# Small products in TensorE's waits, and a new order of VectorE's work, where cross attention meets the feed-forward part

## The chip, the cores and the metric

One core of a Trainium2 chip. The metric is the device time of one launch in microseconds (us).

## The reference

One decoder layer on x (8 batches of 224 rows, 512 wide) with a context of 8 x 750 rows: a masked attention without softmax, a cross attention, and a gated feed-forward part with weights rounded to three values and activations rounded to 8 bits.

```python
x = x + attn(layernorm(x), ...)
x = x + xattn(layernorm(x), ctx, w_q, w_kv, w_proj, w_rel)   # 16 heads of 32, softmax, linear bias
x = x + ffn(layernorm(x), w_gate, w_up, w_down)

def act_quant(x):
    scale = 127.0 / clip(max(abs(x), axis=-1, keepdims=True), 1e-5)
    return clip(round(x * scale), -128, 127) / scale
def bitlinear(x, w):
    return einsum('bsi,oi->bso', act_quant(x), weight_quant(w))
def ffn(x, w_gate, w_up, w_down):                            # 512 -> 2048 -> 512
    gate = silu(bitlinear(x, w_gate))
    return bitlinear(gate * bitlinear(x, w_up), w_down)
```

## The kernel before

The three parts run one after the other, and each starts inside the end of the part ahead. Cross attention goes through 8 batches of 4 slots (4 heads each), and each slot through 16 beats; a beat holds logits and exponentials of this slot, largest logits of the next slot (TensorE writes them, VectorE reduces them), sums over keys on GpSimd, and projections as filler. In the last batch there is little filler left: slots 2 and 3 have none. Slots are numbered 0 to 31 over all batches. At the end of a slot its largest values are turned by TensorE and copied by ScalarE before the next slot's logits start. The feed-forward part works on 14 tiles of 128 rows, four chunks of 512 inner columns each; while TensorE makes gate and up of tile i+1, the other engines round the hidden values of tile i, a DMA transposes them, and TensorE makes the down product. The loop over the tiles 1 to 11 is a hardware loop.

Of the kernel before, what the change touches and what calls it, by code (L numbers as in the profile page):

```python
# [15 lines left out]
P = 128  # L16
# [8 lines left out]
DMA = 16  # L25
# [924 lines left out]
def ternary_ffn(nc, sems, ctx, places, x2, x2_stored, inner, turned, w_deq, out):  # L950
# [59 lines left out]
    x_stats, x_meanvar, x_veps, x_rstd, xn_ready = (sem(n) for n in ("x_stats", "x_meanvar", "x_veps", "x_rstd", "xn_ready"))  # L1010
    x_big_ready, x_amax_ready, x_inv_ready, x_scale_ready, xm_ready, xq_ready = (
        sem(n) for n in ("x_big_ready", "x_amax_ready", "x_inv_ready", "x_scale_ready", "xm_ready", "xq_ready"))
    xq_turned, xq_T_ready = sem("xq_turned"), sem("xq_T_ready")
    deq_ready, gu_full, gate_ready, h_ready = sem("deq_ready"), sem("gu_full"), sem("gate_ready"), sem("h_ready")
    h_big_ready, h_max_ready, h_amax_ready, h_inv_ready, h_scale_ready = (
        sem(n) for n in ("h_big_ready", "h_max_ready", "h_amax_ready", "h_inv_ready", "h_scale_ready"))
    hm_ready, hq_ready, h_turned, hq_T_ready = sem("hm_ready"), sem("hq_ready"), sem("h_turned"), sem("hq_T_ready")
    hq_turned = [sem("hq_turned0"), sem("hq_turned1")]
# [10 lines left out]
    def sync(sp):  # L1029
# [10 lines left out]
        def turn_hidden(i):  # L1040

            for half in range(2):
                cs = slice(half * NC // 2, (half + 1) * NC // 2)
                sp.wait_ge(hq_ready, 2 * i + half + 1)
                if half == 0:
                    wait_count(sp, y_full, i)
                sp.dma_start_transpose(hq_T[:, half * HALF:(half + 1) * HALF],
                                       hq[:, cs].rearrange("p a c -> p (a c)")).then_inc(hq_turned[half], DMA)
# [9 lines left out]
        def rest():  # L1058
            sp.wait_ge(x2_stored, (x2.shape[0] - 1) * DMA)
            sp.wait_ge(*places["context_read"])  # L1060
            load_x(2)
            load_residual(0)
            for i in range(TILES - 1):
                if i + 3 == WHOLE:
                    sp.wait_ge(x2_stored, x2.shape[0] * DMA)
                if i + 3 < TILES:
                    load_x(i + 3)
                if i > 0:
                    load_residual(i)
                turn_hidden(i)  # L1070
            load_residual(TILES - 1)
# [3 lines left out]
    def gpsimd(pool):  # L1075
# [12 lines left out]
        def round_x(i):  # L1088
# [4 lines left out]
            pool.wait_ge(xm_ready, i + 1)  # L1093

        def store(i):
            pool.wait_ge(y_ready, i + 1)
            pool.dma_start(out_rows[i], y[:]).then_inc(stored, DMA)
# [5 lines left out]
        def rest(store_outputs):  # L1103
            normalised(2)
            round_x(2)
            normalised(3)
            store_outputs()
            store(0)
            with pool.Fori(1, TILES - 3) as i:
                round_x(i + 2)  # L1110
                normalised(i + 3)
                store(i)
            round_x(LAST)
            store(TILES - 3)
            store(TILES - 2)
            store(TILES - 1)
            pool.wait_ge(stored, TILES * DMA)
# [3 lines left out]
    def scalar(act):  # L1121
# [4 lines left out]
        def silu(i, c):  # L1126
            act.wait_ge(gu_full, NC * i + c + 1)
            if c == 0:
                act.wait_ge(deq_ready, i + 1)
            if not (is_first(i) and c < 2):  # L1130
                act.wait_ge(h_ready, NC * i + c - 1)
            nc.scalar.activation(gate[:, c % 2], psG[c % 2], ACT.Silu, scale=deq[:, 0:1]).then_inc(gate_ready, 1)
# [14 lines left out]

        def finish_hidden(i, half):

            act.wait_ge(hm_ready, 2 * i + half + 1)  # L1150
            wait_count(act, hq_turned[half], DMA * i)
            cs = slice(half * NC // 2, (half + 1) * NC // 2)
            nc.scalar.activation(hq[:, cs], hm[:, cs], ACT.Identity, bias=magic[:, 1:2]).then_inc(hq_ready, 1)

        def body(i, prep):
            if is_first(i):
                silu(i + 1, 0)
                round_hidden(i, 1)
                silu(i + 1, 1)
                finish_hidden(i, 0)  # L1160
            else:
                round_hidden(i, 0)
                round_hidden(i, 1)
                silu(i + 1, 0)
                finish_hidden(i, 0)
                silu(i + 1, 1)
            finish_hidden(i, 1)
            silu(i + 1, 2)
# [17 lines left out]
    def vector(dve):  # L1186
# [8 lines left out]
        def largest_x(i):  # L1195
            dve.wait_ge(xn_ready, i + 1)
            V.tensor_reduce(x_big[:], xn[:], AX.X, ALU.max, apply_absolute_value=True).then_inc(x_big_ready, 1)

        def scale_of(i, big, amax, inv, scale, big_ready, amax_ready, inv_ready, scale_ready):

            dve.wait_ge(big_ready, i + 1)
            V.tensor_scalar(amax, big, TINY, None, ALU.max).then_inc(amax_ready, 1)
            dve.wait_ge(amax_ready, i + 1)
            V.reciprocal(inv, amax).then_inc(inv_ready, 1)
            dve.wait_ge(inv_ready, i + 1)
            V.tensor_scalar(scale, inv, QMAX, None, ALU.mult).then_inc(scale_ready, 1)

        def scale_x(i):
            scale_of(i, x_big[:], x_amax[:], x_inv[:], x_scale[:], x_big_ready, x_amax_ready, x_inv_ready, x_scale_ready)

        def round_x(i):
            dve.wait_ge(xm_ready, i + 1)
            wait_count(dve, xq_turned, i)
            V.tensor_scalar(xq[:], xm[:], MAGIC, QMAX, ALU.subtract, ALU.min).then_inc(xq_ready, 1)

        def dequantisers(i):

            input_dequantisers(i)
            if not is_first(i):
                down_dequantiser(i - 1)  # L1220

# [10 lines left out]
        def hidden(i, c):  # L1232
            multiply(i, c)
            largest_hidden(i, c)

        def multiply(i, c):
            dve.wait_ge(gate_ready, NC * i + c + 1)
            if c == 0:
# [10 lines left out]
        def hidden_scale(i):  # L1249
            dve.wait_ge(h_big_ready, NC * (i + 1))  # L1250
            V.tensor_reduce(h_max[:], h_big[:], AX.X, ALU.max).then_inc(h_max_ready, 1)
            scale_of(i, h_max[:], h_amax[:], h_inv[:], h_scale[:], h_max_ready, h_amax_ready, h_inv_ready, h_scale_ready)

# [8 lines left out]
        def round_first_half(i):  # L1262

            dve.wait_ge(h_scale_ready, i + 1)
            cs = slice(0, NC // 2)
            V.tensor_scalar(hm[:, cs], h[:, cs], h_scale[:], MAGIC, ALU.mult, ALU.add).then_inc(hm_ready, 1)

        def finish_hidden(i, half):
            dve.wait_ge(hm_ready, 2 * i + 2)
            dve.wait_ge(hq_turned[half], DMA * i)  # L1270
            cs = slice(half * NC // 2, (half + 1) * NC // 2)
            V.tensor_scalar(hq[:, cs], hm[:, cs], MAGIC, QMAX, ALU.subtract, ALU.min).then_inc(hq_ready, 1)

# [9 lines left out]
        def round_first():  # L1283
            dequantisers(0)
            round_x(0)

        def body(i, prep, ahead):
            dequantisers(i + 1)
            if prep:
                scaled(i + 2)  # L1290
            hidden(i + 1, 0)
            hidden(i + 1, 1)
            if prep:
                round_x(i + 2)
            if ahead:
                statistics(i + 3)
            hidden(i + 1, 2)
            hidden(i + 1, 3)
            hidden_scale(i + 1)
            if prep:  # L1300
                add_residual(i)

        def second_half_of_second_tile(take_outputs):
# [7 lines left out]
            take_outputs()  # L1311
            add_residual(0)

        def first_tile():
            hidden(0, 0)
            hidden(0, 1)
# [27 lines left out]
    def tensor(pe):  # L1344
# [11 lines left out]
        def gate_up(i, c):  # L1356
# [6 lines left out]
            for w, bank in enumerate((psG, psU)):  # L1363
                for k in range(KT):
                    last = M.matmul(bank[c % 2], xq_T[:, k], gu_T[w][c // 2][:, k, c % 2 * CW:(c % 2 + 1) * CW],  # L1365
                                    start=k == 0, stop=k == KT - 1)
            last.then_inc(gu_full, 1)

        def turn_hidden(i, half):
            pe.wait_ge(hq_ready, 2 * i + half + 1)  # L1370
            for m in range(HALF):
# [49 lines left out]
def cross_attention(nc, sems, sa, x1, ctx_rows, k_rows, q_rows, x2, shared, w_tern, w_deq, out):  # L1421
# [33 lines left out]
    DENOMINATORS_AT = 2  # L1455
    TURN_AT = 12
    last_counts = (2, 2, 0, 0, 2, 2, 2, 2, 2, 1, 1)
    last_halves_at = [range(sum(last_counts[:k]), sum(last_counts[:k + 1])) for k in range(BEATS)]
# [26 lines left out]
    ]  # L1485
    X_STATS_AT = {(1, 9): 0, (3, 3): 1}
    X_SCALE_AT = {(3, 0): 0, (3, 8): 1}
# [45 lines left out]
    with ExitStack() as ctx:  # L1533
# [391 lines left out]
        def _(dve):  # L1925
# [106 lines left out]
            for b in range(B):  # L2032
                for s in range(NG):
                    n = NG * b + s + 1
                    for k in range(BEATS):
# [7 lines left out]
                        if (ended := ended_before(b, s, k)) and (ended[0] != "Y1" or b == B - 1):  # L2043
                            take(*ended)
                        if k == DENOMINATORS_AT and (b, s) != (0, 0):
                            divide(*((b, s - 1) if s > 0 else (b - 1, NG - 1)))
# [8 lines left out]
                        if b == B - 1 and (s, k) == X_ROUND_AT:  # L2055
                            dve.wait_ge(sa.w_scaled, 2)
                            ffn_round_first()
            divide(B - 1, NG - 1)
            ffn_first_tile()

# [7 lines left out]
        def _(pe):  # L2068
# [129 lines left out]
            def denominators(b, s):  # L2198
# [6 lines left out]
                last.then_inc(den_full, 1)  # L2205

            def last_outputs():
                for what in ("Y0", "Y1"):
# [21 lines left out]
            for b in range(B):  # L2230
                for s in range(NG):
                    n = NG * b + s + 1
                    for k in range(BEATS):
# [5 lines left out]
                        if k in attend_at and (attend_at[k] < NB - 1 or b == B - 1):  # L2239
                            attend(b, s, attend_at[k])  # L2240
                        if k == DENOMINATORS_AT and NG * b + s > 0:
                            ended_slot = (b, s - 1) if s > 0 else (b - 1, NG - 1)
# [4 lines left out]
                        if part := part_at(b, s, k):  # L2247
                            do(*part)
                        if k == TURN_AT and n < NG * B:
                            turn_maxima(n)  # L2250
# [60 lines left out]
```

## Time and profile before

| what | value |
|---|---|
| time, median of 3 runs | 1176.44 us (1171.74 to 1176.93) |
| profiled execution, its own time | 1178.43 us |
| its span | 1176.8 us |
| mean granted clock of TensorE | 0.988 |
| TensorE busy | 1131.5 us (96%) |
| VectorE busy | 789.2 us (67%) |
| ScalarE busy | 558.9 us (47%) |
| GpSimd busy | 616.2 us (52%) |

Times within the profile count from the start of the span. The last cross batch's slots 1 to 3 lie at about 951 to 1006 us, the feed-forward part from there to the end. PE is TensorE, PEld its weight loads, DVE VectorE, ACT ScalarE, POOL GpSimd. A granted clock of 1.00 is 2.4 GHz, one of 0.50 is 1.2 GHz.

### The profile page before, as it was taken

What the parts mean: (1) busy time and instruction counts of PE and PEld (TensorE: products, weight loads), DVE (VectorE), ACT (ScalarE), POOL (GpSimd) and SP (SyncE); (2) the same over time, 40 slices, a digit from 0 to 9 for tenths busy, and PEclk for the clock granted to TensorE, in tenths of its full rate; (3) what the DMA queues carried; (4) which work ended last, traced back from release to release, by engine and by line L of the source; (5) the groups of instructions that cost most, each with busy time, mean ns of one, the idle gap of its engine ahead of it and who ended that gap; (6) DMA issues with size and microseconds to landing.
All of it is one profiled execution on the core that took longest, in us unless ns stands there. A gap on an engine that the chain in (4) does not pass through costs nothing.

```text
span 1176.8 us, 23790 instructions
## 1 busy us (share of the span) xinstructions
PE 1131.5 (96%) x9013; PEld 879.3 (75%) x9029; DVE 789.2 (67%) x1442; ACT 558.9 (47%) x936; POOL 616.2 (52%) x485
## 2 busy tenths in 40 slices
PE   8899999999889999999999999999999988899997
PEld 7787888887768888888888888888888865444443
DVE  7767667776566566666666666676665554788885
ACT  4343434443244445445445444454445444476673
POOL 6011156854345666676666665676676554334330
PEclk9999999999999999999999999999999997999999
DMA  6545727745543245244344344344344675154442
GB/s 201 179 148 168 245 89 251 237 139 172 138 122 92 51 117 143 60 118 129 78 112 119 84 126 109 82 128 114 73 121 109 147 150 112 54 130 110 123 116 72
DMA packets 126898, 149.14 MB, mean 127 GB/s; under 512 B 71545, under 2 KB 83965, under 8 KB 126764
## 3 DMA queue, kind: packets, MB, share of 16 engines
q1 hardware_dynamic: 114995, 125.94, 41.0%
q0 software_dynamic: 11792, 21.81, 5.6%
q8 instruction: 68, 1.11, 0.4%
q14 instruction: 35, 0.28, 0.1%
q10 hardware_dynamic: 8, 0.00, 0.0%
HBM read 69.05 MB, written 17.51 MB: 74 GB/s over the span
## 4 chain that ended last, share of the span: by engine, by line
PE 78%; DVE 8%; issue 4%; ACT 4%; DMA 3%; POOL 2%; SPq 2%; ACTq 0%; DVEq 0%; POOLq 0%
PE xa_psR L2137 29%; PE sa_psR L61 14%; PE xa_psM L2169 8%; PE xa_psO L2193 8%; PE xa_psS L2151 7%; PE sa_psE L840 3%; DVE xa_k_space L1242 2%; PE xa_psR L2094 2%; DVE sa_et L575 1%; PE sa_psO L857 1%; PE xa_psM L1365 1%; DMA cv<-in_ctx_dram 1%; PE xa_psO L1387 1%; POOL sa_g L380 1%; PE xa_psO L2203 1%
## 5 line engine op out<-in xcount | busy, mean ns | idle before, releaser
L1982 DVE TENSOR_REDUCE xa_m_part<-xa_psM 112x1 f32<-112x376 f32 x512 | 266.2, 545 | 214.9 <-PE xa_psM L2169 212.3
L1782 POOL TENSOR_TENSOR xa_sum_space<-xa_sum_space,space 125x896 f32<-125x896 f32 x118 | 251.5, 2131 | 104.8 <-ACT space L1900 100.1
L1900 ACT ACTIVATE space<-xa_psS 125x448 f32<-125x448 f32 x384 | 208.5, 544 | 182.9 <-PE xa_psS L2151 181.1
L2169 PE MATMUL xa_psM<-xa_k,xa_q 104*112 104x376 f32 x496 | 156.0, 355 | 7.0 <-DVE xa_m_part L1982 3.7
L2151 PE MATMUL xa_psS<-xa_q,xa_k 104*125 104x224 f32 x744 | 141.1, 272 | 1.5 <-ACT space L1900 1.4
L2151 PEld LDWEIGHTS xa_psS<-xa_q,xa_k 104*125 104x125 f32 x744 | 133.3, 188 | 6.3 <-ACT space L1900 2.5
L2169 PEld LDWEIGHTS xa_psM<-xa_k,xa_q 104*112 104x112 f32 x496 | 85.0, 178 | 28.2 <-issue 10.5
L2193 PE MATMUL xa_psO<-space,cv 125*32 125x224 f32 x1536 | 97.0, 368 | 1.4 <-ACT space L1900 1.3
L2137 PE MATMUL xa_psR<-xa_cT_hi,w_lo 128*128 128x376 f32 x256 | 91.5, 357 | 0.0
L2137 PE MATMUL xa_psR<-xa_cT_hi,w_hi 128*128 128x376 f32 x256 | 86.6, 338 | 0.1
L2137 PE MATMUL xa_psR<-xa_cT_lo,w_hi 128*128 128x376 f32 x256 | 86.5, 338 | 0.0
L1765 POOL TENSOR_SCALAR xa_oT_hi<-xa_o_f 128x224 fp32r<-128x224 f32 x32 | 24.7, 773 | 111.1 <-DVE xa_o_f L1998 111.1
L2137 PE MATMUL xa_psR<-w_hi,xa_cT_hi 128*125 128x512 f32 x192 | 78.0, 406 | 0.8 <-issue 0.8
L2137 PE MATMUL xa_psR<-w_lo,xa_cT_hi 128*125 128x512 f32 x192 | 77.6, 404 | 0.0
L2137 PE MATMUL xa_psR<-w_hi,xa_cT_lo 128*125 128x512 f32 x192 | 75.9, 395 | 0.0
L61 PE MATMUL sa_psR<-sa_xT_hi,w_hi 128*128 128x224 f32 x256 | 71.8, 281 | 2.5 <-DVE w_lo L666 1.5
L1782 POOL TENSOR_TENSOR xa_sum_space<-space 125x896 f32<-125x896 f32 x31 | 66.0, 2129 | 13.2 <-ACT space L1900 8.4
L1995 DVE RECIPROCAL xa_den<-xa_psO 128x224 f32<-128x224 f32 x32 | 49.9, 1558 | 32.3 <-PE xa_psO L2203 28.0
L61 PE MATMUL sa_psR<-sa_xT_lo,w_hi 128*128 128x224 f32 x256 | 70.3, 274 | 0.0
L61 PE MATMUL sa_psR<-sa_xT_hi,w_lo 128*128 128x224 f32 x256 | 70.3, 274 | 0.0
L1847 ACT ACTIVATE xa_k_st<-xa_psR 128x376 fp32r<-128x376 f32 x64 | 31.0, 484 | 78.4 <-PE xa_psR L2137 77.8
L2137 PEld LDWEIGHTS xa_psR<-xa_cT_hi,w_lo 128*128 128x128 f32 x256 | 48.5, 189 | 18.3 <-issue 18.3
(213 smaller groups left out, 2599.7 us busy)
## 6 DMA issues: line engine op xcount, KB each, us to landing
xa_k<-xa_k_st SPq DMA_DIRECT2D x372, 94.0 KB, 2.2
xa_q<-xa_q_st SPq DMA_DIRECT2D x192, 56.0 KB, 2.0
cv<-in_L_ffn_w_gate_dram SPq DMA_DIRECT2D x16, 512.0 KB, 4.6
cv<-in_L_ffn_w_up_dram SPq DMA_DIRECT2D x16, 512.0 KB, 4.3
cv<-in_L_ffn_w_down_dram SPq DMA_DIRECT2D x16, 512.0 KB, 4.6
cv<-in_ctx_dram POOLq DMA_DIRECT2D x7, 1000.0 KB, 12.3
w_tern<-sa_tern SPq DMA_DIRECT2D x24, 256.0 KB, 3.0
sa_x_raw<-in_x_dram SPq DMA_DIRECT2D x8, 448.0 KB, 6.4
```

The lines of the kernel that those rows point to most:

```text
L61: ins = nc.tensor.matmul(out, left(i, c), right(j, c), start=first and n == 0, stop=last and n == len(terms) - 1)
L840: last = M.matmul(psE[0:T, j, cols], k_rot[own, g, c, t * T:(t + 1) * T], q_rot[own, g, c, t * T:N], start=c == 0, stop=c == 1)
L1765: nc.gpsimd.tensor_scalar(oT_hi[:, s], o_f[:], 1.0, None, ALU.mult).then_inc(oT_hi_ready, 1)
L1782: nc.gpsimd.tensor_tensor(p_sum[:], before, tile, ALU.add).then_inc(p_summed, 1)
L1847: return nc.scalar.activation(out, in_, ACT.Copy, scale=scale)
L1900: nc.scalar.activation(pT[:, (s + i) % 2, j], psS[0:KB, (HG * i + j) % EXP_BANKS, 0:2 * N], ACT.Exp).then_inc(exp_done, 1)
L1982: V.tensor_reduce(m_part[:, t, jj, seg:seg + 1], psM[0:T, seg, 0:SEG], AX.X, ALU.max).then_inc(mx_read, 1)
L1995: V.reciprocal(den[:], psO[:, DEN:DEN + N]).then_inc(den_ready, 1)
L2137: last = M.matmul(out, left(i, k), right(j, k), start=m == 0, stop=m == len(terms) - 1)
L2151: last = M.matmul(psS[0:KB, (HG * i + j) % EXP_BANKS, a * N:(a + 1) * N], keys_of(n)[:, j, col:col + KB], q4[0:ROWS, s, j, :], start=True, ...
L2169: M.matmul(psM[0:T, seg, 0:SEG], q4[0:ROWS, g, jj, t * T:(t + 1) * T], keys_of(n)[:, jj, seg * SEG:(seg + 1) * SEG], start=True, stop=True ...
L2193: last = M.matmul(psO[HD * j:HD * (j + 1), col:col + N], weights, pT[:, (s + i) % 2, j, a * N:(a + 1) * N], start=t == 0 and col == 0, sto ...
```

## The change

In the last cross batch: eleven products of `ones` by `ones` (128 columns, float32, into an unused bank, read by nobody) are issued at six beats of slots 1 and 2; the statistics of the first feed-forward tile go from beat 9 to beat 13 of slot 1; the denominators and the division of slot 30 go from beat 2 to beat 1 of the last slot; the division of the last slot goes behind the first product of hidden values. In the feed-forward part: the first half of the second rounding goes from ScalarE to GpSimd, and the halves get semaphores of their own; ScalarE does one silu between its two first roundings; a gate product is released before its up product; in the loop the largest hidden values are taken for two chunks at once, and the residual is added one tile later in VectorE's order.

```diff
-    X_STATS_AT = {(1, 9): 0, (3, 3): 1}
+    X_STATS_AT = {(1, 13): 0, (3, 3): 1}
+    denominators_at = lambda b, s: 1 if NG * b + s == NG * B - 1 else DENOMINATORS_AT
+    KEEP_BUSY = {(1, 10): 1, (2, 4): 5, (2, 6): 1, (2, 7): 1, (2, 8): 1, (2, 11): 2}
...
# TensorE, cross attention
+            def keep_busy(count):
+                r = bank_of["Y1", B - 1]
+                wait_count(pe, read[r], use_of["Y1", B - 1] - 1)
+                for _ in range(count):
+                    M.matmul(psR[:, r, 0:P], ones[:], ones[:], start=True, stop=True)
...
-                        if k == DENOMINATORS_AT and NG * b + s > 0:
+                        if k == denominators_at(b, s) and NG * b + s > 0:
...
                         if part := part_at(b, s, k):
                             do(*part)
+                        if b == B - 1 and (s, k) in KEEP_BUSY:
+                            keep_busy(KEEP_BUSY[s, k])
# VectorE, cross attention
-                        if k == DENOMINATORS_AT and (b, s) != (0, 0):
+                        if k == denominators_at(b, s) and (b, s) != (0, 0):
                             divide(*((b, s - 1) if s > 0 else (b - 1, NG - 1)))
...
-            divide(B - 1, NG - 1)
-            ffn_first_tile()
+            ffn_first_tile(lambda: divide(B - 1, NG - 1))
# VectorE, feed-forward
-        def first_tile():
-            hidden(0, 0)
+        def first_tile(divide_last):
+            multiply(0, 0)
+            divide_last()
+            largest_hidden(0, 0)
...
+        def largest_pair(i, half):
+            dve.wait_ge(h_ready, NC * i + 2 * half + 2)
+            V.tensor_reduce(h_big[:, 2 * half:2 * half + 2], h[:, 2 * half:2 * half + 2], AX.X, ALU.max,
+                            apply_absolute_value=True).then_inc(h_big_ready, 2)
...
         def body(i, prep, ahead):
-            dequantisers(i + 1)
+            input_dequantisers(i + 1)
             if prep:
                 scaled(i + 2)
-            hidden(i + 1, 0)
-            hidden(i + 1, 1)
+            multiply(i + 1, 0)
+            add_residual(i - 1)
+            down_dequantiser(i)
+            multiply(i + 1, 1)
+            largest_pair(i + 1, 0)
...
-            hidden(i + 1, 2)
-            hidden(i + 1, 3)
+            multiply(i + 1, 2)
+            multiply(i + 1, 3)
+            largest_pair(i + 1, 1)
             hidden_scale(i + 1)
-            if prep:
-                add_residual(i)
# GpSimd, feed-forward
+        def finish_first_half(i):
+            wait_count(pool, hq_turned[0], DMA * i)
+            wait_apart(pool, hm_ready, 2 * i + 1, pool_passed)
+            cs = slice(0, NC // 2)
+            nc.gpsimd.tensor_scalar(hq[:, cs], hm[:, cs], -MAGIC, 1.0, ALU.add, ALU.mult).then_inc(hq_ready[0], 1)
...
             with pool.Fori(1, TILES - 3) as i:
+                finish_first_half(i)
                 round_x(i + 2)
+                store(i - 1)
                 normalised(i + 3)
-                store(i)
# ScalarE, feed-forward
         def body(i, prep):
-            if is_first(i):
-                silu(i + 1, 0)
-                round_hidden(i, 1)
-                silu(i + 1, 1)
-                finish_hidden(i, 0)
-            else:
+            if not is_first(i):
+                act.wait_ge(hq_ready[0], i)
                 round_hidden(i, 0)
-                round_hidden(i, 1)
-                silu(i + 1, 0)
-                finish_hidden(i, 0)
-                silu(i + 1, 1)
-            finish_hidden(i, 1)
+            silu(i + 1, 0)
+            round_hidden(i, 1)
+            silu(i + 1, 1)
+            finish_second_half(i)
# TensorE, feed-forward: gate_up, one signal per product in place of one per pair
                     last = M.matmul(bank[c % 2], xq_T[:, k], gu_T[w][c // 2][:, k, c % 2 * CW:(c % 2 + 1) * CW],
                                     start=k == 0, stop=k == KT - 1)
-            last.then_inc(gu_full, 1)
+                last.then_inc(gu_full, 1)
# SyncE, feed-forward
+                turn_hidden(i)
                 if i > 0:
                     load_residual(i)
-                turn_hidden(i)
```

## Rows read from the trace of the kernel before

**Rows 1.** Windows, 960 to 1000: stretch, length, each engine's busy us, PEclk, DMA, GB/s

```profile
960.00:970.00 10.00, 8.73 (x79) 6.32 (x81) 6.42 (x14) 4.80 (x9) 8.45 (x6) 0.88 0.45 122
970.00:980.00 10.00, 7.98 (x60) 4.94 (x52) 6.30 (x11) 3.15 (x6) 3.53 (x3) 0.84 0.86 207
980.00:990.00 10.00, 9.88 (x64) 6.12 (x66) 5.52 (x15) 4.06 (x7) 4.91 (x4) 0.50 0.88 131
990.00:1000.00 10.00, 7.88 (x88) 5.01 (x84) 2.73 (x4) 5.47 (x11) 3.97 (x5) 0.92 0.01 3
```

**Rows 2.** Timeline, 962 to 994: start, us, engine, line, what [idle before <-releaser]

```profile
967.43 0.36 PE L2176 MATMUL xa_psM<-ident,xa_m_neg 112*4 112x112 f32 x2 [0.64 <-DVE xa_m_neg L1986]
...
976.50 0.88 PE L2169 MATMUL xa_psM<-xa_k,xa_q 104*112 104x376 f32 x2 [1.60 <-DVE xa_m_part L1982]
```

**Rows 3.** Groups by line, 1040 to 1160: what, count | busy, mean ns | idle before

```profile
L1365 PE MATMUL xa_psM<-w_all,xa_sum_space 128*128 128x512 bf16 x165 | 41.1, 380 | 2.7 <-DVE xa_k_space L1242 1.8
...
L1092 POOL TENSOR_SCALAR xa_x_space<-xa_x_space,ff_x_scale 128x512 f32<-128x512 f32 x10 | 6.8, 682 | 2.9 <-DVE ff_x_scale L1206 2.8
```

More of the change, by code:

```diff
@@ L1010, in ternary_ffn @@
     x_stats, x_meanvar, x_veps, x_rstd, xn_ready = (sem(n) for n in ("x_stats", "x_meanvar", "x_veps", "x_rstd", "xn_ready"))
-    x_big_ready, x_amax_ready, x_inv_ready, x_scale_ready, xm_ready, xq_ready = (
-        sem(n) for n in ("x_big_ready", "x_amax_ready", "x_inv_ready", "x_scale_ready", "xm_ready", "xq_ready"))
+    x_step, x_amax_ready, x_scale_ready, xm_ready, xq_ready = (
+        sem(n) for n in ("x_step", "x_amax_ready", "x_scale_ready", "xm_ready", "xq_ready"))
     xq_turned, xq_T_ready = sem("xq_turned"), sem("xq_T_ready")
@@ L1016, in ternary_ffn @@
         sem(n) for n in ("h_big_ready", "h_max_ready", "h_amax_ready", "h_inv_ready", "h_scale_ready"))
-    hm_ready, hq_ready, h_turned, hq_T_ready = sem("hm_ready"), sem("hq_ready"), sem("h_turned"), sem("hq_T_ready")
+    hm_ready, h_turned, hq_T_ready = sem("hm_ready"), sem("h_turned"), sem("hq_T_ready")
+    hq_ready = [sem("hq_ready0"), sem("hq_ready1")]
     hq_turned = [sem("hq_turned0"), sem("hq_turned1")]
@@ L1043, in turn_hidden @@
                 cs = slice(half * NC // 2, (half + 1) * NC // 2)
-                sp.wait_ge(hq_ready, 2 * i + half + 1)
+                sp.wait_ge(hq_ready[half], i + 1)
                 if half == 0:
@@ L1104, in rest @@
             normalised(2)
+            finish_first_half(0)
             round_x(2)
@@ L1107, in rest @@
             store_outputs()
-            store(0)
             with pool.Fori(1, TILES - 3) as i:
+                finish_first_half(i)
                 round_x(i + 2)
+                store(i - 1)
                 normalised(i + 3)
+            finish_first_half(TILES - 3)
+            round_x(LAST)
+            store(TILES - 4)
+            finish_first_half(TILES - 2)
+            for i in range(TILES - 3, TILES):
                 store(i)
[L1113 to L1116, printed above, removed]
             pool.wait_ge(stored, TILES * DMA)
@@ L1126, in silu @@
         def silu(i, c):
-            act.wait_ge(gu_full, NC * i + c + 1)
+            act.wait_ge(gu_full, 2 * (NC * i + c) + 1)
             if c == 0:
@@ L1146, in round_hidden, with finish_second_half @@
             nc.scalar.activation(hm[:, cs], h[:, cs], ACT.Identity, bias=magic[:, 0:1], scale=h_scale[:]).then_inc(hm_ready, 1)
[L1148 to L1153, printed above, removed]
-        def body(i, prep):
-            if is_first(i):
-                silu(i + 1, 0)
-                round_hidden(i, 1)
-                silu(i + 1, 1)
-                finish_hidden(i, 0)
-            else:
-                round_hidden(i, 0)
-                round_hidden(i, 1)
-                silu(i + 1, 0)
-                finish_hidden(i, 0)
-                silu(i + 1, 1)
-            finish_hidden(i, 1)
+        def finish_second_half(i):
+            act.wait_ge(hm_ready, 2 * i + 2)
+            wait_count(act, hq_turned[1], DMA * i)
+            cs = slice(NC // 2, NC)
+            nc.scalar.activation(hq[:, cs], hm[:, cs], ACT.Identity, bias=magic[:, 1:2]).then_inc(hq_ready[1], 1)
+        def body(i, prep):
+            if not is_first(i):
+                act.wait_ge(hq_ready[0], i)
+                round_hidden(i, 0)
+            silu(i + 1, 0)
+            round_hidden(i, 1)
+            silu(i + 1, 1)
+            finish_second_half(i)
             silu(i + 1, 2)
@@ L1196, in largest_x @@
             dve.wait_ge(xn_ready, i + 1)
[L1197 to L1206, printed above, removed]
-        def scale_x(i):
-            scale_of(i, x_big[:], x_amax[:], x_inv[:], x_scale[:], x_big_ready, x_amax_ready, x_inv_ready, x_scale_ready)
+            V.tensor_reduce(x_big[:], xn[:], AX.X, ALU.max, apply_absolute_value=True).then_inc(x_step, 1)
+        def scale_x(i):
+            dve.wait_ge(x_step, 2 * i + 1)
+            V.tensor_scalar(x_amax[:], x_big[:], TINY, None, ALU.max).then_inc(x_amax_ready, 1)
+            dve.wait_ge(x_amax_ready, i + 1)
+            V.reciprocal(x_inv[:], x_amax[:]).then_inc(x_step, 1)
+            dve.wait_ge(x_step, 2 * i + 2)
+            V.tensor_scalar(x_scale[:], x_inv[:], QMAX, None, ALU.mult).then_inc(x_scale_ready, 1)
         def round_x(i):
@@ L1214, in round_x @@
             V.tensor_scalar(xq[:], xm[:], MAGIC, QMAX, ALU.subtract, ALU.min).then_inc(xq_ready, 1)
[L1216 to L1220, printed above, removed]
         def input_dequantisers(i):
@@ L1234, in hidden @@
             largest_hidden(i, c)
+        def largest_pair(i, half):
+            dve.wait_ge(h_ready, NC * i + 2 * half + 2)
+            V.tensor_reduce(h_big[:, 2 * half:2 * half + 2], h[:, 2 * half:2 * half + 2], AX.X, ALU.max,
+                            apply_absolute_value=True).then_inc(h_big_ready, 2)
         def multiply(i, c):
+            dve.wait_ge(gu_full, 2 * (NC * i + c) + 2)
             dve.wait_ge(gate_ready, NC * i + c + 1)
@@ L1251, in hidden_scale @@
             V.tensor_reduce(h_max[:], h_big[:], AX.X, ALU.max).then_inc(h_max_ready, 1)
-            scale_of(i, h_max[:], h_amax[:], h_inv[:], h_scale[:], h_max_ready, h_amax_ready, h_inv_ready, h_scale_ready)
+            dve.wait_ge(h_max_ready, i + 1)
+            V.tensor_scalar(h_amax[:], h_max[:], TINY, None, ALU.max).then_inc(h_amax_ready, 1)
+            dve.wait_ge(h_amax_ready, i + 1)
+            V.reciprocal(h_inv[:], h_amax[:]).then_inc(h_inv_ready, 1)
+            dve.wait_ge(h_inv_ready, i + 1)
+            V.tensor_scalar(h_scale[:], h_inv[:], QMAX, None, ALU.mult).then_inc(h_scale_ready, 1)
         def add_residual(i):
@@ L1264, in round_first_half @@
             dve.wait_ge(h_scale_ready, i + 1)
+            wait_count(dve, hq_ready[0], i)
             cs = slice(0, NC // 2)
@@ L1271, in finish_hidden @@
             cs = slice(half * NC // 2, (half + 1) * NC // 2)
-            V.tensor_scalar(hq[:, cs], hm[:, cs], MAGIC, QMAX, ALU.subtract, ALU.min).then_inc(hq_ready, 1)
+            V.tensor_scalar(hq[:, cs], hm[:, cs], MAGIC, QMAX, ALU.subtract, ALU.min).then_inc(hq_ready[half], 1)
         def copy_first_half(i):
@@ L1283, in round_first @@
         def round_first():
-            dequantisers(0)
+            input_dequantisers(0)
             round_x(0)
         def body(i, prep, ahead):
-            dequantisers(i + 1)
+            input_dequantisers(i + 1)
             if prep:
                 scaled(i + 2)
-            hidden(i + 1, 0)
-            hidden(i + 1, 1)
+            multiply(i + 1, 0)
[3 more added lines that the diff above has]
+            largest_pair(i + 1, 0)
             if prep:
@@ L1311, in second_half_of_second_tile @@
             take_outputs()
-            add_residual(0)
-        def first_tile():
-            hidden(0, 0)
+        def first_tile(divide_last):
+            multiply(0, 0)
+            divide_last()
+            largest_hidden(0, 0)
             hidden(0, 1)
@@ L1366, in gate_up @@
                                     start=k == 0, stop=k == KT - 1)
-            last.then_inc(gu_full, 1)
+                last.then_inc(gu_full, 1)
         def turn_hidden(i, half):
-            pe.wait_ge(hq_ready, 2 * i + half + 1)
+            pe.wait_ge(hq_ready[half], i + 1)
             for m in range(HALF):
```

## The prediction

> In the last cross batch TensorE is the pace-setter only because its clock falls. It is granted 0.88 and 0.84 of full speed over 960 to 980, 0.50 over 980 to 990 and 0.92 over 990 to 1000 [rows 1]; that is 1.2, 1.6, 5.0 and 0.8 us of full clock lost, 8.6 us together. The drop comes behind stretches in which TensorE waits, the longest 1.60 us for a VectorE maximum that queues behind a division [rows 2]. The change puts five small products into that wait and six into others. Two float32 products of 112 columns take 0.36 us [rows 2], so I estimate about 0.2 us each, 2 us in all, nearly all of it inside time that is idle now. The statistics move out of the chain of maxima of slot 1 as well.
>
> If the clock holds, I do not expect all 8.6 us back: at full clock VectorE's maxima and ScalarE's exponentials, 0.54 us a piece on the page, set the pace of those beats. I count a little over half, 5 us, from the whole stretch.
>
> In the feed-forward loop TensorE is nearly full. Its waits ahead of the gate products are 2.7 us over the eleven tiles from 1040 to 1160 [rows 3]. The earlier first rounding, the gate released before the up product, and paired largest values can take most of them: 2 us. Half of the second rounding goes to GpSimd, where 512 columns cost 682 ns [rows 3]; at that rate 1,024 take about 1.4 us, and the transposed half is needed only some 7 us after rounding starts, so I charge nothing. Moving the last division changes VectorE's order, not its work: about 0.5 us.
>
> Sum: 5 + 2 + 0.5 = 7.5 us, from 1176.4 to 1169.0.
>
> The strongest way to the other side: the division of slot 14, now ahead of the rounding of x in VectorE's order, holds up TensorE's transposition of x, the clock falls in the last slot instead, the products add their 2 us, some 5 us of clock are lost there, and it ends at 1183.
>
> I predict 1169.0 us, range 1163 to 1176; faster by over 0.5% 0.63, within 0.5% 0.30, slower 0.07.

## The result and the profile after

The changed kernel takes 1167.69 us (median of 12 runs, 1164.99 to 1173.11) against 1174.08 us for the kernel before on the same chips (12 runs, 1169.23 to 1181.33): a ratio of 0.9945, 95% interval 0.9928 to 0.9962, or 6.4 us. The kernel before spreads widely, and the run whose profile stands ahead of the prediction (1178.43 us) is one of its long ones; the changed kernel's profiled run took 1167.93 us, with a span of 1166.3 us and a mean granted clock of 0.996 against 0.988.

The windows of the changed kernel that answer to [rows 1] (same columns):

```profile
960.00:970.00 10.00, 8.98 (x86) 6.64 (x84) 7.01 (x16) 4.87 (x9) 7.13 (x6) 1.00 0.50 129
970.00:980.00 10.00, 9.41 (x75) 6.99 (x78) 8.26 (x16) 4.31 (x10) 5.49 (x5) 1.00 0.90 189
980.00:990.00 10.00, 8.62 (x115) 5.39 (x108) 5.28 (x13) 5.43 (x10) 5.90 (x7) 1.00 0.80 146
990.00:1000.00 10.00, 8.43 (x96) 4.85 (x90) 1.74 (x5) 5.50 (x9) 3.09 (x3) 1.00 0.18 54
```

In this run the clock no longer falls. TensorE's rows in the changed kernel's timeline that answer to [rows 2], with the products (L2223) and the transposition of x (L1363):

```profile
966.61 0.35 PE L2187 MATMUL xa_psM<-ident,xa_m_neg 112*4 112x112 f32 x2 [0.64 <-DVE xa_m_neg L1998]
...
972.33 1.29 PE L2223 MATMUL xa_psR<-ones 128*128 128x128 f32 x10
974.09 0.89 PE L2180 MATMUL xa_psM<-xa_k,xa_q 104*112 104x376 f32 x2 [0.47 <-DVE xa_m_part L1994]
...
987.98 0.38 PE L1363 MATMUL xa_psR<-xa_ident_b,xa_x_space 128*128 128x128 bf16 x4 [1.09 <-DVE xa_x_space L1215]
```

The wait of 1.60 us is 0.47 us, since the five products, ten matrix instructions of float32, stand in it for 1.29 us. The transposition of x now waits 1.09 us for VectorE, as the division stands ahead of the rounding; in this run the clock holds all the same.

The changed kernel's groups by line, 1030 to 1150, about the same tiles as [rows 3] (same columns), with the new operations:

```profile
L1375 PE MATMUL xa_psM<-w_all,xa_sum_space 128*128 128x512 bf16 x165 | 41.1, 379 | 0.6
L1233 DVE TENSOR_REDUCE ff_h_big<-xa_k_space 128x2 f32<-128x1024 f32 x23 | 28.1, 1220 | 2.4
...
L1100 POOL TENSOR_SCALAR xa_c_space<-xa_c_space 128x1024 bf16<-128x1024 f32 x11 | 11.4, 1038 | 23.1 <-ACT xa_c_space L1156 23.1
```

TensorE's waits ahead of the first and third chunks (those in xa_psM) fall from 2.7 to 0.6 us. The gain can also be read from the starts of the second and third chunks of one tile, first in the kernel before, then in the changed one:

```profile
1087.57 1.89 PE L1365 MATMUL xa_psS<-w_all,xa_sum_space 128*128 128x512 bf16 x8
1089.69 1.90 PE L1365 MATMUL xa_psM<-w_all,xa_sum_space 128*128 128x512 bf16 x8 [0.23 <-DVE xa_k_space L1242]
```

```profile
1089.95 1.89 PE L1375 MATMUL xa_psS<-w_all,xa_sum_space 128*128 128x512 bf16 x8
1091.73 1.90 PE L1375 MATMUL xa_psM<-w_all,xa_sum_space 128*128 128x512 bf16 x8
```

From start to start it is 2.12 us before and 1.78 us after. The period of the loop is read from one operation of each tile, the hidden scale on VectorE (start, us). First the kernel before, then the changed one:

```profile
1063.63 0.15 DVE L1206 TENSOR_SCALAR ff_h_scale<-ff_h_inv 128x1 f32<-128x1 f32 x1
1074.62 0.15 DVE L1206 TENSOR_SCALAR ff_h_scale<-ff_h_inv 128x1 f32<-128x1 f32 x1
1085.62 0.15 DVE L1206 TENSOR_SCALAR ff_h_scale<-ff_h_inv 128x1 f32<-128x1 f32 x1
```

```profile
1067.37 0.15 DVE L1258 TENSOR_SCALAR ff_h_scale<-ff_h_inv 128x1 f32<-128x1 f32 x1
1078.08 0.15 DVE L1258 TENSOR_SCALAR ff_h_scale<-ff_h_inv 128x1 f32<-128x1 f32 x1
1088.79 0.15 DVE L1258 TENSOR_SCALAR ff_h_scale<-ff_h_inv 128x1 f32<-128x1 f32 x1
```

10.99 us before, 10.71 after; over eleven tiles that is 3.1 us.

### The profile page after: what moved, and what is told of

Read it like the earlier page. It is cut to its first block, busy times and chain, and to the rows that moved or that the text cites. A ratio compares the mean times of both kernels' runs of the same rounds, so it can differ in the third digit from the quotient of the medians.

```text
span 1166.3 us, 23924 instructions
## 1 busy us (share of the span) xinstructions
PE 1123.8 (96%) x9035; PEld 877.0 (75%) x9051; DVE 785.2 (67%) x1418; ACT 543.9 (47%) x923; POOL 628.7 (54%) x498
## 4 chain that ended last, share of the span: by engine, by line
PE 85%; DVE 5%; SPq 3%; DMA 3%; ACT 2%; issue 1%; POOL 0%; DVEq 0%; ACTq 0%; POOLq 0%
PE xa_psR L2148 29%; PE sa_psR L61 14%; PE xa_psM L2180 8%; PE xa_psO L2204 7%; PE xa_psS L2162 6%; PE xa_psO L1397 4%; PE xa_psM L1375 4%; PE sa_psE L840 3%; PE xa_psS L1375 3%; PE xa_psR L2105 2%; DVE sa_et L575 1%; PE sa_psO L857 1%; SPq L1685 1%; DMA cv<-in_ctx_dram 1%; PE xa_psO L2214 1%
## 5 line engine op out<-in xcount | busy, mean ns | idle before, releaser
L2204 PE MATMUL xa_psO<-space,cv 125*32 125x224 f32 x1536 | 93.7, 359 | 0.7 <-ACT space L1912 0.6
```

The costliest lines, as they stand in the source:

```text
L2204: last = M.matmul(psO[HD * j:HD * (j + 1), col:col + N], weights, pT[:, (s + i) % 2, j, a * N:(a + 1) * N], start=t == 0 and col == 0, sto ...
```

## Experiments

The two theories: A, the products keep the clock up and are the larger part of the gain; B, most of it is the feed-forward part, and the fall of the clock in the one profile of before was deeper than usual. Three kernels, each with a part of the change left out or put in alone, were timed together against 29 runs of the kernel before (median 1173.72 us, 1169.31 to 1179.73).

### The changed kernel without its products

```diff
-    KEEP_BUSY = {(1, 10): 1, (2, 4): 5, (2, 6): 1, (2, 7): 1, (2, 8): 1, (2, 11): 2}
+    KEEP_BUSY = {}
```

> The changed kernel without its eleven products; all else stays. Theory A (the products keep TensorE's clock up, and that is the larger part of the gain): the granted clock falls again behind the wait of slot 2, to 0.5 to 0.8 over 975 to 985, slot 2 takes 18 to 20 us instead of 15.6, and the median is 1171 to 1172 us against 1167.7. Rival B (most of the gain is the feed-forward loop and the new order; the clock of the profiled run of before was an unlucky one): the median stays at 1167 to 1168.5 us.

Measured: 1169.56 us (12 runs, 1165.79 to 1176.63), ratio 0.9960, interval 0.9942 to 0.9978. Its windows (same columns as above):

```profile
970.00:980.00 10.00, 7.98 (x56) 5.54 (x52) 7.35 (x14) 3.69 (x7) 5.79 (x5) 0.88 0.86 164
980.00:990.00 10.00, 9.89 (x77) 5.79 (x77) 3.91 (x12) 4.24 (x8) 4.88 (x3) 0.60 0.93 189
```

The clock falls again, though the statistics and the division keep their new places, so it is the products that hold it in this slot. Slot 2, between the joined maxima that end slots 1 and 2 (967.95 and 985.40), takes 17.45 us, against 15.41 with the products. The time lies between the two theories. By the medians the products are worth 1.9 us (1169.56 against 1167.69), a part and not the larger one; this difference alone is hardly clear of the spread of the runs.

### The kernel before with the products alone

The same table `KEEP_BUSY`, `keep_busy` and its call, put into the kernel before.

> The kernel before with the eleven products alone. Theory A: clock near 1.00 over 970 to 990, slot 2 some 4 us shorter, median 1169 to 1171 us against 1174.1. Rival B: within 1 us of the kernel before, 1173 to 1175 us. The loop's period stays at 10.99 us by both.

Measured: 1171.74 us (12 runs, 1167.69 to 1174.44), ratio 0.9978, interval 0.9962 to 0.9994: 2.0 us by the medians. Its windows:

```profile
970.00:980.00 10.00, 9.04 (x71) 6.49 (x67) 7.84 (x14) 3.98 (x8) 4.18 (x4) 1.00 0.78 181
980.00:990.00 10.00, 8.56 (x95) 5.73 (x95) 6.09 (x15) 6.37 (x12) 4.88 (x3) 1.00 0.94 168
```

The clock is full, and slot 2 takes 15.39 us (967.89 to 983.28) where the profile of before has 19.53 (967.21 to 986.74). The median lies between the two theories here too. That it moves by 2.0 and not by 4 fits a fall that is less deep in an ordinary run. Over the 29 runs of before, the five with a mean clock below 0.9895 have a median of 1178.0 us, the eight above 0.9935 one of 1171.7; the median clock is 0.992, and with the products alone 0.995.

### The feed-forward part alone

```diff
# against the changed kernel
-    X_STATS_AT = {(1, 13): 0, (3, 3): 1}
+    X_STATS_AT = {(1, 9): 0, (3, 3): 1}
-    denominators_at = lambda b, s: 1 if NG * b + s == NG * B - 1 else DENOMINATORS_AT
+    denominators_at = lambda b, s: DENOMINATORS_AT
+    KEEP_BUSY = {}
-            ffn_first_tile(lambda: divide(B - 1, NG - 1))
+            divide(B - 1, NG - 1)
+            ffn_first_tile(lambda: None)
```

> The feed-forward part of the changed kernel alone: no products, and the statistics, the denominators and the last division stay where they were before. Theory A: the period of the loop is 10.70 us, which over eleven tiles gives 3.2 us, and the cross batch keeps its fall of the clock: 1170.5 to 1171.5 us. Rival B: 1167 to 1169 us.

Measured: 1170.01 us (12 runs, 1166.47 to 1174.31), ratio 0.9967, interval 0.9951 to 0.9983: 3.7 us, the larger part by the medians, and again between the two theories. The intervals of the two parts are wide, 2.0 to 5.8 us for this one and 0.7 to 4.5 us for the products, and they overlap, so the order of the two is not shown by the times alone. The loop's period is 10.70 us (1085.37 to 1096.07), as expected. The clock falls as before, to 0.83 and 0.53 in the two windows from 970 to 990. The two parts multiply to the whole: 0.9967 x 0.9978 = 0.9945. For the new order in the cross batch little is left: beside the feed-forward part, the kernel took 1169.56 us with the new order (and no products) and 1170.01 without it, a difference within the noise. No run had the new order alone. The last division is one example: from the end of the last sums over keys to the joining of the first tile's largest hidden values it takes 8.90 us here, where the division comes first (1006.57 to 1015.47), and 9.06 us in the changed kernel (999.09 to 1008.15).

### The changed kernel with ScalarE's old order

```diff
-            silu(i + 1, 0)
-            round_hidden(i, 1)
+            if is_first(i):
+                silu(i + 1, 0)
+                round_hidden(i, 1)
+            else:
+                round_hidden(i, 1)
+                silu(i + 1, 0)
             silu(i + 1, 1)
```

> The changed kernel with one line moved back in the loop: ScalarE rounds both halves of the hidden values before its first silu, as it did before the change; GpSimd's half, paired largest values and the split signal stay. If ScalarE's order is what took TensorE's wait out of the loop, the period goes back from 10.70 to 10.9 to 11.0 us, with a wait of about 0.2 us ahead of the third chunk's gate product, released by VectorE's first product; if paired largest values or GpSimd's half did it, the period stays within 0.05 us of 10.70.

Measured: 1179.42 us in one run; the period is 11.83 us (1082.57 to 1094.40 between hidden scales), worse than before the change. TensorE's timeline over one tile:

```profile
1093.84 1.89 PE L1379 MATMUL xa_psM<-w_all,xa_sum_space 128*128 128x512 bf16 x8
1095.57 1.89 PE L1379 MATMUL xa_psS<-w_all,xa_sum_space 128*128 128x512 bf16 x8
1098.47 1.90 PE L1379 MATMUL xa_psM<-w_all,xa_sum_space 128*128 128x512 bf16 x8 [1.01 <-DVE xa_k_space L1247]
1100.26 1.90 PE L1379 MATMUL xa_psS<-w_all,xa_sum_space 128*128 128x512 bf16 x8
```

The wait sits where it was expected, ahead of the third chunk, but it is 1.01 us and not 0.2: the order counts for more than in the kernel before. A likely reason, read from the traces and not tested, is that there the rounding started earlier against TensorE. In the changed kernel the hidden scale starts 0.56 us after TensorE's first gate product of the tile (1088.79 and 1088.23); before it started 0.22 us ahead of it (1085.62 and 1085.84).

### The kernel before with ScalarE's new order alone

```diff
                 round_hidden(i, 0)
-                round_hidden(i, 1)
                 silu(i + 1, 0)
+                round_hidden(i, 1)
                 finish_hidden(i, 0)
```

> The kernel before with one line moved in the loop: ScalarE's first silu goes between its two first roundings, as in the change. If that order alone takes TensorE's wait out of the loop, the period falls from 10.99 to 10.70 us and the wait ahead of the third chunk's gate product (0.23 us in each tile) is gone. If the half of the second rounding that went to GpSimd is needed too, because it stands ahead of the second silu on ScalarE, the wait ahead of the third chunk goes but one ahead of the fourth chunk stays, and the period is 10.80 to 10.95 us.

Measured: 1182.48 us in one run, beside 1172.51 of the kernel before; the period is 11.76 us (1073.55 to 1085.31), 11.87 in the next tile. ScalarE's timeline:

```profile
1099.27 0.69 ACT L1132 ACTIVATE xa_q_space<-xa_psM,ff_deq 128x512 f32<-128x512 f32 x1 [0.66 <-PE xa_psM L1365]
1099.86 1.23 ACT L1146 ACTIVATE xa_c_space<-xa_k_space,magic,ff_h_scale 128x1024 f32<-128x1024 f32 x1
1100.99 1.14 ACT L1153 ACTIVATE xa_c_space<-xa_c_space,magic 128x1024 bf16<-128x1024 f32 x1
1102.03 0.67 ACT L1132 ACTIVATE xa_q_space<-xa_psS,ff_deq 128x512 f32<-128x512 f32 x1
```

TensorE's timeline of the same kernel, third and fourth chunk:

```profile
1100.90 1.90 PE L1365 MATMUL xa_psM<-w_all,xa_sum_space 128*128 128x512 bf16 x8
1103.54 1.90 PE L1365 MATMUL xa_psS<-w_all,xa_sum_space 128*128 128x512 bf16 x8 [0.75 <-DVE xa_k_space L1242]
```

Alone, the order makes the loop slower. In that tile ScalarE waits 0.66 us for the first chunk, where it used to round in that time, and then rounds 1.23 us and finishes a half in 1.14 us (L1153) before the second silu. The wait ahead of the third chunk is gone; one of 0.75 us stands ahead of the fourth. Both expectations were too mild; the second had the place of the wait right.

This kernel has no products, so its cross batch is a fourth trace of the clock's fall. Its window from 970 to 980:

```profile
970.00:980.00 10.00, 8.13 (x49) 5.12 (x49) 7.16 (x13) 3.59 (x8) 3.57 (x3) 0.83 0.96 192
```

The clock falls behind the same wait of 1.60 us, but from 980 to 990 it is back at 1.00, and slot 2 takes 16.79 us (966.63 to 983.42).

### The changed kernel with single maxima

```diff
-            multiply(i + 1, 0)
+            hidden(i + 1, 0)
             add_residual(i - 1)
             down_dequantiser(i)
-            multiply(i + 1, 1)
-            largest_pair(i + 1, 0)
+            hidden(i + 1, 1)
...
-            multiply(i + 1, 2)
-            multiply(i + 1, 3)
-            largest_pair(i + 1, 1)
+            hidden(i + 1, 2)
+            hidden(i + 1, 3)
```

> The changed kernel with the four largest values of a tile taken one by one in the loop, each behind its own product, in place of two pairs. If paired largest values are part of the gain, the period rises from 10.70 to 10.85 us or more. If they bring nothing, since VectorE is not what ends TensorE's waits, it stays at 10.70, and the hidden scale is ready some 0.5 us earlier against TensorE's first gate product, as one 686 ns operation stands behind the last product in place of one of 1220 ns.

Measured: 1172.64 us in one run, the period 10.95 us (1082.36 to 1093.31). VectorE's timeline over the first two products, then TensorE's fourth chunk:

```profile
1095.44 0.75 DVE L1243 SCALAR_TENSOR_TENSOR xa_k_space<-xa_psM,ff_deq,xa_q_space 128x512 f32<-128x512 f32 x1 [0.26 <-ACT xa_q_space L1142]
1096.23 0.69 DVE L1248 TENSOR_REDUCE ff_h_big<-xa_k_space 128x1 f32<-128x512 f32 x1
1096.83 0.74 DVE L1265 SCALAR_TENSOR_TENSOR xa_c_space<-xa_psO,ff_deq,xa_c_space 128x512 f32<-128x512 f32 x1
1097.68 0.21 DVE L1225 TENSOR_SCALAR ff_deq<-w_deq,ff_h_amax 128x1 f32<-128x1 f32 x1
1097.96 0.75 DVE L1243 SCALAR_TENSOR_TENSOR xa_k_space<-xa_psS,ff_deq,xa_q_space 128x512 f32<-128x512 f32 x1
...
1098.76 1.47 PE L1373 MATMUL xa_psS<-w_all,xa_sum_space 128*128 128x512 bf16 x6 [0.19 <-DVE xa_k_space L1243]
```

The pairs are needed: a maximum behind the first product holds the second back, and the fourth chunk waits 0.19 us in each tile. The scale is ready earlier, as expected (0.08 us after the first gate product in place of 0.56), and that does not help.

The cross batch is that of the changed kernel, products and all, and slot 2 takes 15.40 us (967.60 to 983.00). But here the clock falls in the slot behind it:

```profile
990.00:1000.00 10.00, 8.67 (x84) 4.68 (x76) 1.16 (x4) 3.84 (x8) 3.99 (x5) 0.84 0.17 54
```

It is 0.50 from 990 to 992, behind the wait of 1.09 us ahead of the transposition of x. From the joined maxima that end slot 2 to the last group of sums over keys it takes 17.17 us (983.00 to 1000.17), against 15.58 in the changed kernel's own profile (981.79 to 997.37).

What TensorE waited for in the stretch from 1040 to 1140 (the view of waits: us in total, times, longest), in the kernel before, with ScalarE's old order, with its new order alone, and with single maxima; for the changed kernel the view is empty:

```profile
PE xa_psM L1365 <- DVE xa_k_space L1242: 1.8, 8, 0.2
PE xa_psO L1387 <- DMA xa_c_space<-xa_c_space: 0.5, 1, 0.5
```

```profile
PE xa_psM L1379 <- DVE xa_k_space L1247: 7.7, 8, 1.0
```

```profile
PE xa_psS L1365 <- DVE xa_k_space L1242: 6.7, 9, 0.7
```

```profile
PE xa_psS L1373 <- DVE xa_k_space L1243: 1.6, 9, 0.2
```

## Why the prediction was right in sum and wrong in its parts

**Main cause: the feed-forward loop, 3.7 us by the medians; the clock held up by the products is the second, 2.0 us.** With the feed-forward part of the change alone the kernel took 1170.0 us against 1173.7, a ratio of 0.9967; with the products alone 1171.7, a ratio of 0.9978. Their product, 0.9945, is the ratio of the whole change, which took 1167.7 us where 1169.0 was forecast. The forecast had 5 us for the cross batch and 2 for the loop; it was 2.0 us for the products (interval 0.7 to 4.5), and 3.7 for the feed-forward part (2.0 to 5.8); between that part alone and the whole change lie 2.3 us for all that was done in the cross batch. The intervals overlap, so the order of the two is not certain. One term was too high and one too low, and the errors cancelled: that the sum came out so near is luck.

**The step that failed first: a little over half of the lost clock, 5 us, was to come back in the whole stretch of slots 1 to 3 of the last cross batch.** The mechanism was right. The products hold the granted clock at 1.00 (2.4 GHz) from 970 to 990 us where it was 0.84 and 0.50; without them, all else changed, it fell to 0.88 and 0.60. In the kernel before it fell behind a stretch in which TensorE had been waiting for VectorE's maxima, the longest wait 1.60 us behind VectorE's division (reciprocal and product), whose first row is:

```profile
974.01 1.56 DVE L1995 RECIPROCAL xa_den<-xa_psO 128x224 f32<-128x224 f32 x1 [0.42 <-PE xa_psO L2203]
```

The Trainium skill (TensorE: Matmul & The Clock Gate, "What's actually happening") says of this clock that "the default state is throttled, and activity releases the throttle"; the traces agree in that products put into the waits kept it at full, with 19.53 us for the third slot of the last batch (slot 2, counted from 0) in the profile of before and 15.39 us with the products alone. They do not show that being busy brings it back at once: from 978 to 990 us TensorE was busy for 11.88 of 12.00 us at 0.50.

What was off is the size: it was read from one profile of a run that took 1178.4 us at a mean clock of 0.988, and the median run of this kernel takes 1173.7 at 0.992. For that one run 5 us was not too much: from the joining of slot 1's largest logits to the first tile's hidden scale it took 68.5 us, and 62.3 with the products alone. In the four profiles without the products slot 2 took 19.53, 18.82, 17.45 and 16.79 us; in the four with them 15.41, 15.39, 15.41 and 15.40. The same wait of 1.60 us stands in all four without them, so the depth of the fall is a matter of the single run, and the products take the variation of that slot away. A product was priced at about 0.2 us and took 0.26, but the five in the long wait cost nothing: TensorE's next product behind it starts 7.71 us after the joining of the slot's largest logits, and 7.72 us without them.

**The second term: 2 us for the loop, from waits of 2.7 us in eleven tiles.** It was under-sized. The period fell from 10.99 to 10.71 us, 0.28 x 11 = 3.1 us, a little more than the listed waits. The list has 0.23 us a tile ahead of the third chunk; from start to start the third chunk came 2.12 us behind the second before the change and 1.78 us after, 0.34 less, and the fourth came 0.06 us later behind the third (1.73 and 1.79), which makes the 0.28. There is little more to be had from waits in the loop: by the same page of the Trainium skill ("Wait — 56ns, not 53.3ns?") 48 products of 512 columns at 215.7 ns and 4 of 128 at 55.6 ns make an estimate of 10.58 us for a tile, and the trace's 10.71 agrees within 0.13.

**The list of causes in the loop held, but as a set and not as a sum.** The forecast added an earlier first rounding, an earlier release of the gate, and paired largest values. ScalarE's new order put alone into the kernel before did harm, a period of 11.76 us; the changed kernel with ScalarE's old order gave 11.83, and with single maxima 10.95, where 0.04 us of the gain is left. In each, TensorE's wait stands at another chunk or is of another length (0.23 us at the third before, 0.75 at the fourth, 1.01 at the third, 0.19 at the fourth); in the changed kernel there is none. In the kernel with the new order alone, the half of the second rounding that ScalarE still had, 1.14 us, stood ahead of the second silu; that GpSimd's taking this half is what removes that wait is read from this timeline, as no run moved that half by itself. Nor was the earlier release of the gate product run alone.

**GpSimd's half: charged nothing, rightly.** 1,024 columns took 1,038 ns where 1.4 us was worked out from a 512-column operation of 682 ns, and from 1040 to 1140 us the view of TensorE's waits is empty.

**The last division: 0.5 us forecast, none found.** From the last sums over keys to the joining of the first tile's largest hidden values it is 8.90 us with the division first and 9.06 us with the division behind the first product. VectorE has the same work in either order, as the forecast itself said.

**The way to the other side** was that the division of the third slot's sums (slot 30 of all, called slot 14 by mistake), now ahead of the rounding of x on VectorE, holds up TensorE, that the clock falls in the last slot instead, and that the kernel ends at 1183 us. It came true in part. TensorE's transposition of x waits 1.1 us in all four profiles with the new order. In three of them the clock stays at 1.00 there; in the fourth, of the kernel with single maxima, it fell to 0.50 behind that wait and the last slot took 1.6 us longer (17.17 against 15.58). So the products do not rule out a fall behind the new wait; where one was seen it cost 1.6 us and not the 5 us feared.

## What to carry to other kernels

A wait's length in one loop does not say what removing its cause is worth: put the new order alone and see where the wait goes next, for in a loop 0.4 us above the estimate from its products alone (10.99 against 10.58 us) at least two moves, ScalarE's order and the paired maxima, had to come together. Work that only holds the clock is worth what an ordinary run loses, so look at the granted clocks of many runs before pricing it from one trace. Dummy products can be free where TensorE waits for another engine: here five of them, 1.29 us, fitted into a wait of 1.60 us and held nothing up.

## What the runs showed of the hardware that was not expected

- The clock fell after waits that were short one by one: 1.60 us was the longest in the stretch. Two stretches of the kernel before, just ahead of its long fall and inside it (the view of stretches, same columns as in the first fence):

```profile
974.00:976.00 2.00, 0.90 (x6) 0.72 (x6) 1.96 (x3) 1.31 (x3) 0.00 (x0) 1.00 0.88 306
...
984.00:986.00 2.00, 2.00 (x18) 0.94 (x13) 0.08 (x1) 0.46 (x1) 1.92 (x2) 0.50 0.91 169
```

  TensorE is busy for 0.90 of 2.00 us at a full clock, and for all of 2.00 us at half. Being busy throughout did not bring the clock back at once: it stayed at 0.50 for about 12 us (978 to 990). The length varies from run to run: in the kernel with ScalarE's new order alone, behind the same wait, the clock was 0.71, 0.50 and 0.93 in the three stretches from 974 to 980 and at full from 980.
- A product of 128 float32 columns shows as two matrix instructions; five of them took 1.29 us in the changed kernel, 0.26 us each.
- On GpSimd an addition and multiplication with constants over 1,024 columns, float32 to bfloat16, took 1,038 ns, and a subtraction and multiplication with two values per row over 512 columns 2,083 ns (the normalisation of x in the changed kernel):

```profile
L1087 POOL TENSOR_SCALAR xa_x_space<-xa_x_space,ff_x_mv,ff_x_rs 128x512 f32<-128x512 f32 x10 | 20.8, 2083 | 2.1 <-issue 2.1
```
